# Contexts for statistics loaded by whole rows, raw columns read at a step of twelve, ternary weights among the last expert rounds

## The chip, the cores and the metric

The kernel runs on one core of one Trainium2 chip. The metric is the device time of one execution in microseconds. A core has TensorE (PE, with its weight loads as PEld), VectorE (DVE), ScalarE (ACT) and GpSimd (POOL), a sequencer for transfers (SP, with its queue SPq), and 16 DMA engines that move data between the memory outside (HBM) and the memory of the core, which has 128 partitions.

## What is computed

Two layers, each of an attention of 56 tokens in each of 8 batches over a context of 1500 rows of 128 columns, and of a feed-forward part. Layer 0 has a mixture of eight experts behind its attention. Layer 1 normalises the context's rows first, by mean and variance of each row, and its feed-forward part has ternary weights.

```python
x = x + tanh(g_xattn[0]) * L0_xattn(layernorm(x), ctx)          # 16 heads of 8
x = x + tanh(g_ffn[0]) * L0_experts(layernorm(x))               # 8 experts, each over all tokens, the winner's result is kept
x = x + tanh(g_xattn[1]) * L1_xattn(layernorm(x), ctx)          # cn = layer_norm(ctx); k, v = split(cn @ Wkv); 16 heads of 64
x = x + tanh(g_ffn[1]) * L1_bitlinear(layernorm(x))             # weights rounded to -1, 0, 1 times a scale

def weight_quant(w):
    scale = 1.0 / clip(mean(abs(w)), 1e-05)
    return clip(round(w * scale), -1, 1) / scale
```

The softmax of an attention is a sum over all 1500 rows, so the order in which rows are taken has no meaning, if keys, values and the statistics of a row go together.

## The kernel before

The program is written engine by engine, with semaphores between them; each engine runs its list in the order in which it is written. There are three stages. The first attention (to about 221 us) goes through the eight batches, 24 places a batch. The experts follow: 16 rounds, eight on the row tiles 0 to 2 (rounds 0 to 7, 336 tokens) and eight on row tile 3 (rounds 8 to 15, 112 tokens). In round `r` TensorE makes the up products of expert `r`, transposes the weighted tokens of the next, and makes the down products of expert `r - 1` (`down`), which wait until VectorE has added the expert before (`expert_added`, from `add_expert`). Last comes the second attention, from about 312 us, again in eight steps, with keys and values of context `b + 2` made in step `b`.

Keys and values of a context in layer 1 are made in three chunks (kind "C" in `item`): TensorE multiplies 125 raw rows at a time, held transposed in `xT` (128 columns in the partitions, 1500 rows in a row), with the weights `wkv`; the 125 rows are the stationary operand, a weight load. VectorE then scales each row by its reciprocal deviation (`stb`), and all that follows keeps that order: row `t * 125 + p` lies in tile `t`, partition `p`.

The statistics need the same contexts with rows in the partitions. They are loaded by the view `ctx_h`, 125 partitions with twelve rows each (`ctxN` for contexts 0 to 3, `QS` for 4 to 7, two buffers each). `stats1(b, k)` makes them on VectorE: twelve operations over 128 columns, then five small ones over the twelve tiles; GpSimd takes the root (`context_rstd`). Context 0's stand at the end of the first attention, those of contexts 1 to 7 in the rounds 0 to 7, so many a round as `STATS_BY_ROUND` says. A load into a buffer waits on the issuing queue until the statistics of the context that lay there are taken: context 2 for context 0's, context 3 for context 1's, 6 for 4's, 7 for 5's. Behind context 7 the weights `bw1`, `bw2` of the last part are issued, then the raw context 2 and others.

`attended(1)` adds the attention's result to the tokens of row tile 3 and stands ahead of round 0 on VectorE.

The ternary weights (`weight_means`, `weight_scales`, `ternary`) are made on VectorE behind the rounds, between the chunks of context 2 and the first queries of the second attention. TensorE sums the means over partitions in bank 1 (`wmean_done`), and its first query product waits until that is read (`wmean_read`).

In the names of the rows `mx`, `mxc` are maxima of scores, `moe` the experts' sum, `values` the keys and values of layer 1.

Of the kernel before, what the change touches and what calls it, by code (L numbers as in the profile page):

```python
# [20 lines left out]
B, S, D = 8, 56, 128  # L21
NK = 1500
H = 16
KT, NT = 125, 12
# [6 lines left out]
CH, NCH = 500, 3  # L31
# [20 lines left out]
RSTD_TILE = 2  # L52
RING_S, RING_P, RING_OWN = 3, (8, 12), 6
FREE_ACC = 8
STATS_BY_ROUND = (8, 15, 15, 11, 9, 10, 14, 9)
KV_WEIGHTS_AT = (8, 12, 17)
NEAR_OUT_AT, NEAR_X_AT = (13, 14, 15), 17
NEAR_Z_AT, NEAR_LOGITS_AT, NEAR_BEST_AT, NEAR_WEIGHED_AT = (0, 2, 3), (4, 5, 7), 8, (18, 21, 23)
FIRST_STATS_AT = 11
FAR_OUT, FAR_Z, FAR_LOGITS, DISPATCH, BIAS = 0, 2, 3, 4, 5  # L60
CONTEXT0_IN, T0_BANKS = (7, 8, 9), (5, 2, 3)
ROUNDS = 2 * NE
TAKEN_LATER, HIGH_LATER, LOW_LATER = 1, 3, 4
# [135 lines left out]
def build(nc, t, out):  # L199
    ctx = ExitStack()  # L200
    with ctx:
# [217 lines left out]
        A0, A1 = attention_sems(0), attention_sems(1)  # L419

        block = ctx.enter_context(nc.Block())
        ctx_h = t["ctx_1024"].rearrange("b (t p) d -> b p t d", t=NT)
        NCONST, NW, NMOE, NX, NBC = [0], [0], [0], [0], [0]
        counts = {"k_in": 0, "w_in": 0, "moe_in": 0, "x_in": 0, "v_in": 0}

# [265 lines left out]
        def _(v):  # L691
# [176 lines left out]
            def weight_scales():  # L868

                v.wait_ge(E["wmean_done"], 1)  # L870
                link(nc.vector.tensor_scalar(wqs[:, 2:4], bank[1][:, 0:2], 1.0 / (D * FF), EPS, ALU.mult, ALU.max), "wmean_read")
                link(nc.vector.reciprocal(wqs[:, 4:6], wqs[:, 2:4]))

            def ternary(k):
# [283 lines left out]
            def tokens_added(part):  # L1158
# [9 lines left out]
                link(last, "expert_added")  # L1168
                statistics(x, ts, 1.0 + EPS, EPS * EPS)

            attended(1)
            logits, best, second, winner = routing(1)
            parts = iter([(b, k) for b in range(1, B) for k in range(NT + 1)])
            for r in range(ROUNDS):
                part, e = divmod(r, NE)
                if e == BIAS + 1:
                    add_bias(part)
                if r < NE:
                    for _ in range(STATS_BY_ROUND[r]):
                        stats1(*next(parts))  # L1180
                if r in CONTEXT0_IN:
                    item(A1, L1, "C", r - CONTEXT0_IN[0], 7, 0, 0)
                if r == FAR_LOGITS:
                    logits()
                elif r == FAR_LOGITS + 1:
                    best()
                elif r == FAR_LOGITS + 2:
                    second()
                    winner()
                if e == NE - 1:  # L1190
                    tokens_added(part)
                else:
                    add_expert(r)
                if r == FAR_OUT:
                    normalised(x, z, 2, PARTS[1])
                if r - 1 in CONTEXT0_IN:
                    low_half(0, r - 1 - CONTEXT0_IN[0])
                if r == NE + 1:
                    v.wait_ge(E["xw_ready"], NE)
                    normalised(x, z, 3, PARTS[0])  # L1200

            for c in range(NCH):
                item(A1, L1, "C", c, C1_SECOND[c], 1, 1)
# [4 lines left out]
            for c in range(NCH):  # L1208
                item(A1, L1, "C", c, C1_SECOND[c], 2, 0)
            signal(nc.vector.tensor_scalar(nident, identb[0:64, 0:64], -1.0, None, ALU.mult), "nident_ready")  # L1210
            weight_means()
            for half in range(2):
                v.wait_ge(E["q1_first_hi"], half + 1)
                cols = slice(half * HALF, half * HALF + HALF)
                signal(nc.vector.tensor_tensor(QB[0:64, 0, cols], bank[2 + half][0:64, 0:HALF], QS[0:64, 0, cols], ALU.subtract),
                       "q1_first_lo")
            weight_scales()
            ternary(0)
            ternary(1)
            signal(nc.vector.memset(wqs[:, 7:8], -ROUND))  # L1220
            link(nc.vector.tensor_scalar(wqs[:, 6:7], wqs[:, 3:4], tgates[:, 3:4], None, ALU.mult))

            def query_low(h):

# [308 lines left out]
        def _(pe):  # L1533
# [8 lines left out]
            def item(A, L, kind, c, bk, after, b, par):  # L1542

                if after is not None:
                    need(pe, *released(A, L, after, after[2]))
                elif bk == FREE_ACC:
                    need(pe, A["normed"], b - (1 if kind == "V" else 2))
                elif kind in "CT":
                    need(pe, A["sum_rec"], 4 * (b - 2))
                if kind == "T":  # L1550
                    need(pe, A["klo_ready"], NCH * b + c + 1)
                    for k in range(TPC):
                        last = nc.tensor.transpose(key_rows(bk, kind, par)[:, k, :], split[:, c * TPC + k, :],  # L1553
                                                   identb[0:KT, 0:KT])
                    last.then_inc(A["tr_done"], 1)
                elif kind == "K":
                    if c == 0:
                        need(pe, A[f"ctx_in{par}"], ctx_count(b, par))
                    nc.tensor.matmul(side_bank(bk, kind, par)[:, 0:CH], wkT[:],  # L1559
                                     xT[:, par, c * CH:c * CH + CH], start=True, stop=True).then_inc(A["kproj"], 1)  # L1560
                elif kind in "CV":
                    if kind == "C" and c == 0:
                        need(pe, A[f"raw_in{par}"], 16 * (b // 2 + 1))
                    for k in range(TPC):
                        kk = (c * TPC + k) * KT
                        last = nc.tensor.matmul(side_bank(bk, kind, par)[0:KT, k * 128:k * 128 + 128], xT[:, par, kk:kk + KT],  # L1566
                                                wvT[:] if kind == "V" else wkv[:], start=True, stop=True)
                    last.then_inc(A["vproj"], 1)
                elif kind == "M":
                    rt, j = L.max_chunk(c, b)  # L1570
                    need(pe, A["max_taken"], L.nmax * b + c - 1)
                    if L.n == 1 and rt == 0:
                        need(pe, A["tr_evac"], NCH * b + j + 1)
                    if L.n == 0 and rt == 0:
                        need(pe, A["khi_ready"], NCH * b + j + 1)
                    rows, keys = slice(rt * L.rows, rt * L.rows + L.rows), slice(j * CH, j * CH + CH)
                    nc.tensor.matmul(bank[(c + par) % 2][:, 0:CH],  # L1577
                                     (QM if L.n == 0 else QS)[:, bass.ds(b, 1), rows].rearrange("p o n -> p (o n)"),
                                     khi[par][:, keys] if L.n == 0 else main_keys(b)[:, keys],
                                     start=True, stop=True).then_inc(A["max_scores"], 1)  # L1580
                elif kind == "R":

                    need(pe, A["max_block"], b + 1)
                    need(pe, A["normed"], b - 1)
                    for rt in range(L.tiles):
                        half, col = divmod(rt * L.rows, L.split)
                        last = nc.tensor.matmul((bank[7], acc_bank[par])[half][L.spare:L.spare + 32, col:col + L.rows],
                                                MB[0:L.rows, rt, :], identb[0:L.rows, 0:L.rows], start=True, stop=True,
                                                tile_position=(0, L.spare))
                        if col + L.rows == L.split or rt == L.tiles - 1:  # L1590
                            last.then_inc(A["max_row"], 1)
# [277 lines left out]
            for r in range(ROUNDS):  # L1869
# [19 lines left out]
                if e == DISPATCH:  # L1889
                    if part == 0:  # L1890
                        pe.wait_ge(E["logit_ready"], 2)
                    else:
                        pe.wait_ge(A1["v_ready"], NCH)
                    pe.wait_ge(E["winner_ready"], part + 1)
                    for k, i in enumerate(range(ts.start, ts.stop)):
                        last = nc.tensor.transpose(bank[7][0:NE, k * RT:k * RT + RT], sm[:, 7, i, :], ident[0:RT, 0:RT])
# [7 lines left out]
                if r in CONTEXT0_IN:  # L1904
                    c = r - CONTEXT0_IN[0]
                    if c == 0:
                        pe.wait_ge(E["bias_read"], 1)
                    item(A1, L1, "C", c, 7, ("C", c - 1, 0) if c else None, 0, 0)
            down(ROUNDS - 1)
            for c in range(NCH):  # L1910
                item(A1, L1, "T", c, T0_BANKS[c], None, 0, 0)
# [12 lines left out]
                item(A1, L1, "C", c, C1_SECOND[c], ("C", c, 1), 2, 0)  # L1924
            pe.wait_ge(E["expert_added"], ROUNDS)
            tokens(4, 1, bank[6])
            pe.wait_ge(A1["v_ready"], 3 * NCH)
            for c in range(NCH):
                item(A1, L1, "T", c, T1_SECOND[c], None, 1, 1)
            pe.wait_ge(E["wabs_ready"], 2)  # L1930
            done(nc.tensor.matmul(bank[1][:, 0:2], ones[:], wqs[:, 0:2], start=True, stop=True), "wmean_done")
            pe.wait_ge(E["zT_ready"], 5)

            def query(h):
# [15 lines left out]


            pe.wait_ge(E["nident_ready"], 1)
            pe.wait_ge(E["wmean_read"], 1)
            for kind, c in first_queries():
                if kind == "Q":
                    query(c)
                elif kind == "N":
                    negate(c)
                else:
                    rt, j = L1.max_chunk(c, 0)  # L1960
                    if j == 0:
                        pe.wait_ge(E["q1_first_hi"], 1 if rt < 3 else 2)
                    item(A1, L1, "M", c, None, None, 0, 0)
# [66 lines left out]
```

## Time and profile before

| | us |
|---|---|
| median of three runs | 616.14 (614.82 to 616.35) |
| the profiled execution | 614.59 |
| its span, first to last instruction | 613.0 |
| TensorE busy | 543.5 (89%) |
| VectorE busy | 462.8 (76%) |
| ScalarE busy | 330.2 (54%) |
| GpSimd busy | 205.5 (34%) |

The rows further down are from that one execution; its time is 1.6 us above its span. Busy shares are means over stages with different limits, so each step of the change is read in the stage where it stands. A line number is that of the kernel before.

### The profile page before, as it was taken

Reading aid. Unit: us, or ns where it says so; the run is one execution under the profiler, and the core shown is the slowest. Engines: PE = TensorE matmul, PEld = TensorE weight load, DVE = VectorE, ACT = ScalarE, POOL = GpSimd, SP = SyncE. Lnnn points to the kernel's source line nnn. Section 1 sums busy time; section 2 is a strip of 40 time slices with the busy share of each in tenths; the row PEclk is TensorE's granted clock in tenths of the full one; section 3 lists DMA queues with packets and bytes.
Section 4 is the critical chain, followed back from the end, with each engine's and each line's share of the span. In section 5 each row is a group of like instructions: output and inputs, shape, how many; then the busy total and the mean of one; then the engine's idle time right before and its main releaser. Section 6 shows DMA issues by size and latency. Waiting matters only on the chain.

```text
span 613.0 us, 12162 instructions
## 1 busy us (share of the span) xinstructions
PE 543.5 (89%) x4450; PEld 322.0 (53%) x4450; DVE 462.8 (76%) x1047; ACT 330.2 (54%) x724; POOL 205.5 (34%) x245
## 2 busy tenths in 40 slices
PE   4778899999999897789988999999999999899844
PEld 2336566677677676669943334443444353355333
DVE  4877778878875755767488697978888888656896
ACT  2435677776775875344535563646464645343414
POOL 1400000000000146443000747575757667544500
PEclk9879999999999999798979999999999999999885
DMA  5341513744668233043410000201100000000000
GB/s 142 81 120 33 134 56 79 196 121 77 192 166 180 84 101 101 27 112 91 110 63 0 2 14 0 65 17 47 46 19 0 14 1 14 1 2 0 1 1 15
DMA packets 40498, 38.63 MB, mean 63 GB/s; under 512 B 16784, under 2 KB 32504, under 8 KB 40440
## 3 DMA queue, kind: packets, MB, share of 16 engines
q1 hardware_dynamic: 40440, 37.87, 23.4%
q8 instruction: 35, 0.57, 0.4%
q14 instruction: 23, 0.19, 0.1%
HBM read 26.42 MB, written 0.23 MB: 43 GB/s over the span
## 4 chain that ended last, share of the span: by engine, by line
PE 44%; DVE 11%; DMA 2%; ACT 1%; issue 1%; POOL 0%; DVEq 0%; POOLq 0%; ACTq 0%
PE bank L1644 12%; PE bank L1614 6%; PE bank L1577 5%; PE bank L1616 5%; PE bank L1566 3%; DVE mxc L763 3%; PE bank L1864 2%; PE bank L1942 2%; DMA QS<-in_ctx 2%; PE bank L1979 1%; PE bank L1877 1%; DVE rsum L806 1%; PE bank L1655 1%; DVE st L827 1%; PE bank L1553 1%
## 5 line engine op out<-in xcount | busy, mean ns | idle before, releaser
L763 DVE TENSOR_REDUCE mxc<-bank 128x1 f32<-128x500 f32 x336 | 213.8, 667 | 70.1 <-PE bank L1577 67.1
L1380 ACT ACTIVATE P<-bank 125x448 f32<-125x448 f32 x240 | 122.4, 546 | 62.4 <-PE bank L1616 41.4
L435 POOL TENSOR_TENSOR partial<-w,partial 125x448 f32<-125x448 f32 x69 | 80.2, 1184 | 15.4 <-ACT w L1380 12.5
L654 POOL TENSOR_TENSOR MB<-mx,mmask 128x224 bf16<-128x224 f32 x16 | 9.6, 600 | 222.8 <-DVE mx L769 188.4
L1609 PE MATMUL bank<-QS,KS 128*128 128x224 bf16 x384 | 66.5, 265 | 4.6 <-ACT P L1380 3.1
L1614 PE MATMUL bank<-QS,KS 128*128 128x448 bf16 x192 | 68.5, 357 | 0.9 <-ACT QB L1308 0.9
L1616 PE MATMUL bank<-QB,KS 128*128 128x448 bf16 x192 | 68.0, 354 | 0.0
L1577 PE MATMUL bank<-KS,QS 128*128 128x500 bf16 x168 | 62.4, 379 | 4.4 <-DVE mxc L763 4.4
L1380 ACT ACTIVATE w<-bank 125x448 f32<-125x448 f32 x96 | 49.7, 546 | 28.2 <-PE bank L1616 27.2
L435 POOL TENSOR_TENSOR partial<-P,partial 125x448 f32<-125x448 f32 x39 | 48.5, 1250 | 4.0 <-ACT P L1380 2.6
L1609 PEld LDWEIGHTS bank<-QS,KS 128*128 128x128 bf16 x384 | 32.9, 100 | 29.3 <-ACT P L1380 10.1
L1864 PE MATMUL bank<-w,O 128*112 128x128 f32 x256 | 34.4, 293 | 11.6 <-DVE moe L1147 11.6
L1644 PE MATMUL bank<-P,values 125*64 125x448 f32 x192 | 43.1, 556 | 0.0
L1644 PE MATMUL bank<-w,values 125*64 125x448 f32 x192 | 42.6, 548 | 0.6 <-ACT w L1380 0.6
L1614 PEld LDWEIGHTS bank<-QS,KS 128*128 128x128 bf16 x192 | 18.8, 98 | 42.7 <-issue 21.4
L1577 PE MATMUL bank<-halves,QB 128*128 128x500 bf16 x84 | 32.5, 398 | 7.6 <-DVE mxc L763 7.1
L1632 PE MATMUL bank<-P,values 125*32 125x168 f32 (+1 forms) x1152 | 38.8, 263 | 0.0
L1864 PEld LDWEIGHTS bank<-w,O 128*112 128x112 f32 x256 | 32.2, 194 | 12.4 <-DVE moe L1147 12.4
L1577 PE MATMUL bank<-partial,QB 128*128 128x500 bf16 x84 | 32.0, 391 | 4.0 <-DVE mxc L763 4.0
L1632 PEld LDWEIGHTS bank<-P,values 125*32 125x32 f32 x1152 | 29.7, 109 | 10.2 <-issue 4.1
L1559 PE MATMUL bank<-xT,wkT 128*128 128x500 f32 x48 | 27.7, 662 | 7.3 <-DMA xT<-in_ctxT 7.3
L1461 ACT ACTIVATE O<-bank,b 128x336 f32<-128x336 f32 (+1 forms) x64 | 25.2, 448 | 16.2 <-PE bank L1877 15.8
(214 smaller groups left out, 918.9 us busy)
## 6 DMA issues: line engine op xcount, KB each, us to landing
xT<-in_ctxT SPq DMA_DIRECT2D x16, 750.0 KB, 4.4
KS<-halves SPq DMA_DIRECT2D x48, 93.8 KB, 2.7
KS<-partial SPq DMA_DIRECT2D x32, 93.8 KB, 2.4
ctxN<-in_ctx SPq DMA_DIRECT2D x4, 750.0 KB
QS<-in_ctx SPq DMA_DIRECT2D x4, 750.0 KB
w<-in_L_ffn_w SPq DMA_DIRECT2D x2, 1024.0 KB
KS<-O SPq DMA_DIRECT2D x16, 93.8 KB, 2.2
KS<-KS SPq DMA_DIRECT2D x8, 187.5 KB, 2.5
```

What stands on the lines that cost most here:

```text
L435: unit.tensor_tensor(SP[:, half, :], a, other, ALU.add).then_inc(A[f"sum{half}"], 1)
L763: nc.vector.tensor_reduce(mxc[:, rt * NCH + j:rt * NCH + j + 1], bank[(c + par) % 2][:, 0:CH], AX.X, ALU.max)\
L1380: nc.scalar.activation(probabilities(L, k), score_bank[k % RING_S][0:KT, 0:HALF], ACT.Exp, scale=scale)\
L1461: done(nc.scalar.activation(hT[:, r % 2, c, ts.start * RT:ts.stop * RT], bank[2 + c][:, 0:n], ACT.Relu, bias=b1[:, e, c:c + 1]), "hidden_r ...
L1559: nc.tensor.matmul(side_bank(bk, kind, par)[:, 0:CH], wkT[:], xT[:, par, c * CH:c * CH + CH], start=True, stop=True).then_inc(A["kproj"], 1)
L1577: nc.tensor.matmul(bank[(c + par) % 2][:, 0:CH], (QM if L.n == 0 else QS)[:, bass.ds(b, 1), rows].rearrange("p o n -> p (o n)"), khi[par][ ...
L1609: last = nc.tensor.matmul(dst[:, j * 224:j * 224 + 224], KS[:, par, g, keys], QS[:, bass.ds(b, 1), g * 224:g * 224 + 224].rearrange("p o n ...
L1614: nc.tensor.matmul(dst[:, 0:HALF], main_keys(b)[:, keys], QS[:, bass.ds(b, 1), cols].rearrange("p o n -> p (o n)"), start=True, stop=False)
L1616: last = nc.tensor.matmul(dst[:, 0:HALF], low_keys(b)[:, keys], QB[:, bass.ds(b, 1), cols].rearrange("p o n -> p (o n)"), start=False, sto ...
L1632: last = nc.tensor.matmul(acc_bank[par][32 * g:32 * g + 32, lo:lo + n_], VS0[:, par, t_, g, first:first + 32], probabilities(L, 2 * t_ + h ...
L1644: last = nc.tensor.matmul(acc_bank[par][rows, 0:n_], KV[:, 1 + b % 3, t_, :], p, start=(t_ == 0), stop=(t_ == NT - 1), tile_position=(0, L ...
L1864: last = nc.tensor.matmul(bank[6][0:RT, k * 128:k * 128 + 128], hT[:, r % 2, c, i * RT:i * RT + RT], w2[:, e, c, :], start=(k == 0 and c = ...
```

## The change

There are three edits.

The view `ctx_h` takes twelve adjacent rows into a partition: row `p * 12 + t` lies in partition `p`, tile `t`. A load then has one piece of 6,144 adjacent bytes for each of 125 partitions, where it had twelve pieces of 512. The raw columns of layer 1's chunks follow: tile `t` takes every twelfth column of `xT`, from column `t` on, as weights. In the first attention (kind "V") the order stays.

The statistics of context 1 stand ahead of `attended(1)`; those of the others are spread more evenly over the rounds.

The ternary weights move from behind the rounds into the rounds of row tile 3: the two reductions to round 8, scale and first weight to round 10, the second to round 12, a last product to round 13. Their sum over partitions goes to bank 7, behind round 9's down product; the dispatch transposes of round 12, in the same bank, wait until it is read. The transposes of context 1, the first query and the first maxima wait for less, or later.

```diff
-STATS_BY_ROUND = (8, 15, 15, 11, 9, 10, 14, 9)
+STATS_AHEAD, STATS_BY_ROUND = NT + 1, (9, 11, 11, 9, 9, 10, 11, 8)
+MEANS_AT = 8
...
-        ctx_h = t["ctx_1024"].rearrange("b (t p) d -> b p t d", t=NT)
+        ctx_h = t["ctx_1024"].rearrange("b (p t) d -> b p t d", t=NT)
...
-                link(nc.vector.tensor_scalar(wqs[:, 2:4], bank[1][:, 0:2], 1.0 / (D * FF), EPS, ALU.mult, ALU.max), "wmean_read")
+                link(nc.vector.tensor_scalar(wqs[:, 2:4], bank[7][:, 0:2], 1.0 / (D * FF), EPS, ALU.mult, ALU.max), "wmean_read")
...
+            parts = iter([(b, k) for b in range(1, B) for k in range(NT + 1)])
+            for _ in range(STATS_AHEAD):
+                stats1(*next(parts))
             attended(1)
...
+                if r == MEANS_AT:
+                    weight_means()
+                elif r == MEANS_AT + 2:
+                    weight_scales()
+                    ternary(0)
+                elif r == MEANS_AT + 4:
+                    ternary(1)
+                elif r == MEANS_AT + 5:
+                    signal(nc.vector.memset(wqs[:, 7:8], -ROUND))
+                    link(nc.vector.tensor_scalar(wqs[:, 6:7], wqs[:, 3:4], tgates[:, 3:4], None, ALU.mult))
...
-            weight_means()
...
-            weight_scales()
-            ternary(0)
-            ternary(1)
...
+                    in_order, by_rows = xT[:, par].rearrange("d (t p) -> d t p", t=NT), xT[:, par].rearrange("d (p t) -> d t p", t=NT)
                     for k in range(TPC):
-                        kk = (c * TPC + k) * KT
-                        last = nc.tensor.matmul(side_bank(bk, kind, par)[0:KT, k * 128:k * 128 + 128], xT[:, par, kk:kk + KT],
+                        last = nc.tensor.matmul(side_bank(bk, kind, par)[0:KT, k * 128:k * 128 + 128],
+                                                (in_order if kind == "V" else by_rows)[:, c * TPC + k],
                                                 wvT[:] if kind == "V" else wkv[:], start=True, stop=True)
...
-                        pe.wait_ge(A1["v_ready"], NCH)
+                        pe.wait_ge(E["wmean_read"], 1)
...
+                if r == MEANS_AT + 2:
+                    pe.wait_ge(A1["v_ready"], NCH)
+                    pe.wait_ge(E["wabs_ready"], 2)
+                    done(nc.tensor.matmul(bank[7][:, 0:2], ones[:], wqs[:, 0:2], start=True, stop=True), "wmean_done")
...
-            pe.wait_ge(A1["v_ready"], 3 * NCH)
             for c in range(NCH):
+                if c == NCH - 1:
+                    pe.wait_ge(A1["v_ready"], 2 * NCH + 1)
                 item(A1, L1, "T", c, T1_SECOND[c], None, 1, 1)
-            pe.wait_ge(E["wabs_ready"], 2)
-            done(nc.tensor.matmul(bank[1][:, 0:2], ones[:], wqs[:, 0:2], start=True, stop=True), "wmean_done")
...
-            pe.wait_ge(E["wmean_read"], 1)
...
+                    if c == 0:
+                        pe.wait_ge(A1["v_ready"], 3 * NCH)
```

VectorE from the end of the first attention to the third expert, before. BN_STATS are the twelve operations of a context, whose five small steps are left out; L890 is `attended(1)`, L1145 and L1147 add the experts.

```order
L799 TENSOR_TENSOR O<-bank,rsum 128x4x56
L890 TENSOR_TENSOR moe<-bank,bo_bc 112x128
...
L827 BN_STATS st<-ctxN 125x6 x8
L1145 TENSOR_SCALAR moe<-bank,sm 112x128 x3
...
L827 BN_STATS st<-ctxN 125x6 x10
L1147 SCALAR_TENSOR_TENSOR moe<-bank,sm,moe 112x128 x3
...
L827 BN_STATS st<-ctxN 125x6 x12
L1147 SCALAR_TENSOR_TENSOR moe<-bank,sm,moe 112x128 x3
```

The same place on VectorE after the change, with line numbers one higher:

```order
L800 TENSOR_TENSOR O<-bank,rsum 128x4x56
L828 BN_STATS st<-ctxN 125x6 x12
...
L891 TENSOR_TENSOR moe<-bank,bo_bc 112x128
...
L828 BN_STATS st<-ctxN 125x6 x9
L1146 TENSOR_SCALAR moe<-bank,sm 112x128 x3
...
L828 BN_STATS st<-ctxN 125x6 x7
L1148 SCALAR_TENSOR_TENSOR moe<-bank,sm,moe 112x128 x3
L828 BN_STATS st<-ctxN 125x6 x5
...
L1148 SCALAR_TENSOR_TENSOR moe<-bank,sm,moe 112x128 x3
```

Context 1's twelve stand ahead of `attended(1)` now, and the first operations of context 3 ahead of the second expert's addition instead of the third's.

VectorE from the chunks of context 2 to the first maximum of the second attention, before (L753 are the chunks, L1210 the negated identity, L1215 the low halves of the first queries):

```order
L753 SCALAR_TENSOR_TENSOR values<-bank,stb,bkv 125x2x64 x12
L1210 TENSOR_SCALAR P<-identb 64x64
L866 TENSOR_REDUCE wqs<-bw 128x1 x2
L1215 TENSOR_TENSOR QB<-bank,QS 64x448 x2
L871 TENSOR_SCALAR wqs<-bank 128x2
...
L882 TENSOR_SCALAR bw2t<-bw 128x512
...
L763 TENSOR_REDUCE mxc<-bank 128x1
```

And after (L1234 is the low half of a later query):

```order
L754 SCALAR_TENSOR_TENSOR values<-bank,stb,bkv 125x2x64 x12
L1223 TENSOR_SCALAR P<-identb 64x64
L1227 TENSOR_TENSOR QB<-bank,QS 64x448 x2
L764 TENSOR_REDUCE mxc<-bank 128x1 x3
L1234 TENSOR_TENSOR QB<-bank,QS 64x7x56
```

What stood between them is in the rounds 8 to 13.

TensorE in round 10 to 12 after the change, with the semaphores that it waits for (L1920 is the sum of the means, L1885 the up products, L1727 the next tokens' transpose, L1904 the dispatch transpose, L1872 the down products):

```order
L1920 MATMUL bank<-wqs,ones 128x2 [waits wabs_ready,v_ready_1]
L1885 MATMUL bank<-partial,w 128x112 [waits hidden_ready,xwT_ready]
...
L1727 MATMUL bank<-ident,halves 128x112 [waits xwT_ready,xw_ready]
L1872 MATMUL bank<-w,O 112x128 [waits hidden_ready,expert_added]
...
L1904 MATMUL bank<-ident,sm 8x112 [waits winner_ready,wmean_read]
```

Before, the sum stood behind the transposes of context 1, ahead of the first query (L1942):

```order
L1553 MATMUL bank<-identb,values 128x125 [waits klo_ready_1,v_ready_1]
...
L1553 MATMUL bank<-identb,values 128x125 [waits klo_ready_1]
...
L1931 MATMUL bank<-wqs,ones 128x2 [waits wabs_ready]
L1942 MATMUL bank<-zT,wq 128x392 [waits wmean_read,tr_evac_1,nident_ready,zT_ready]
L1577 MATMUL bank<-KS,QS 128x500 [waits tr_evac_1,q1_first_hi]
```

It is gone from there, and the first query's wait for the means with it.

## Rows read from the trace of the kernel before

**Rows 1.** TensorE's timeline, 216 to 335: start us, us, engine, line, operation, shapes, count

```profile
230.25 2.79 PE L1864 MATMUL bank<-w,O 128*112 128x128 f32 x24
...
235.54 2.79 PE L1864 MATMUL bank<-w,O 128*112 128x128 f32 x24
...
249.18 4.85 PE L1864 MATMUL bank<-w,O 128*112 128x128 f32 x24 [8.10 <-DVE moe L1147]
...
275.99 4.38 PE L1864 MATMUL bank<-w,O 128*112 128x128 f32 x24 [2.24 <-DVE moe L1147]
...
309.90 0.83 PE L1553 MATMUL bank<-identb,values 125*128 125x125 bf16 x12 [1.50 <-DVE values L753]
...
312.49 1.64 PE L1942 MATMUL bank<-zT,wq 128*128 128x392 f32 x2 [0.85 <-DVE wqs L871]
...
318.25 0.82 PE L1942 MATMUL bank<-zT,wq 128*128 128x392 f32 x2
...
332.15 0.82 PE L1942 MATMUL bank<-zT,wq 128*128 128x392 f32 x2
```

**Rows 2.** VectorE's timeline, 205 to 335; in brackets the idle time before and its releaser

```profile
222.80 0.29 DVE L890 TENSOR_TENSOR moe<-bank,bo_bc 112x128 f32<-112x128 f32 x1 [1.52 <-PE bank L1844]
...
227.90 0.87 DVE L1145 TENSOR_SCALAR moe<-bank,sm 112x128 f32<-112x128 f32 x3 [2.01 <-PE bank L1864]
...
245.91 2.44 DVE L827 BATCH_NORM_STATS2 st<-ctxN 125x6 f32<-125x128 f32 x12 [7.54 <-DMA ctxN<-in_ctx]
...
306.65 3.19 DVE L753 SCALAR_TENSOR_TENSOR values<-bank,stb,bkv 125x128 f32<-125x128 f32 x12 [1.50 <-issue]
...
309.84 1.26 DVE L866 TENSOR_REDUCE wqs<-bw 128x1 f32<-128x512 f32 x2
...
312.27 0.17 DVE L872 RECIPROCAL wqs<-wqs 128x2 f32<-128x2 f32 x1
...
315.67 0.68 DVE L763 TENSOR_REDUCE mxc<-bank 128x1 f32<-128x500 f32 x1
```

**Rows 3.** Chain of work that ended last, in order of time: start us, us, what

```profile
261.80 12.40 DMA QS<-in_ctx
...
299.48 2.63 PE bank L1566 x24
...
466.27 0.87 PE bank L1566 x8
```

**Rows 4.** Stretches: us, busy of PE, PEld, DVE, ACT, POOL, granted clock, DMA share, GB/s

```profile
199.00:203.00 4.00, 3.05 (x52) 1.94 (x54) 1.52 (x9) 3.60 (x9) 1.84 (x6) 1.00 0.82 325
218.00:238.00 20.00, 19.99 (x154) 16.55 (x147) 15.02 (x52) 13.46 (x34) 10.61 (x20) 1.00 0.36 103
249.20:253.90 4.70, 4.70 (x25) 4.68 (x26) 3.26 (x18) 1.08 (x4) 3.19 (x6) 0.57 0.00 0
312.50:318.20 5.70, 5.70 (x10) 2.46 (x11) 4.27 (x10) 1.43 (x4) 0.00 (x0) 0.51 0.53 170
457.69:487.20 29.51, 29.00 (x167) 13.18 (x164) 25.11 (x49) 15.94 (x32) 19.76 (x17) 1.00 0.04 7
```

**Rows 5.** The issuing queue's timeline, 205 to 335: loads of contexts

```profile
213.99 0.28 SPq L553 DMA_DIRECT2D ctxN<-in_ctx  x1
...
216.40 10.76 SPq L558 DMA_DIRECT2D QS<-in_ctx  x2
...
230.09 4.92 SPq L553 DMA_DIRECT2D ctxN<-in_ctx  x1
...
255.55 6.51 SPq L558 DMA_DIRECT2D QS<-in_ctx  x2
```

**Rows 6.** Groups by line and form: busy us, mean ns of one, idle before

```profile
L1566 PEld LDWEIGHTS bank<-wkv,xT 128*125 128x125 f32 x192 | 23.6, 190 | 3.3 <-DVE rsum L806 1.4 <-DVE values L753 0.9
...
L842 DVE TENSOR_TENSOR partial<-st 125x12 f32<-125x12 f32 x8 | 1.5, 184 | 0.3
...
L843 DVE TENSOR_TENSOR partial<-partial 125x12 f32<-125x12 f32 x8 | 1.4, 172 | 0.3
```

More of the change, by code:

```diff
@@ L1169, in tokens_added @@
                 statistics(x, ts, 1.0 + EPS, EPS * EPS)
+            parts = iter([(b, k) for b in range(1, B) for k in range(NT + 1)])
+            for _ in range(STATS_AHEAD):
+                stats1(*next(parts))
             attended(1)
             logits, best, second, winner = routing(1)
-            parts = iter([(b, k) for b in range(1, B) for k in range(NT + 1)])
             for r in range(ROUNDS):
@@ L1216, in _ @@
                        "q1_first_lo")
-            weight_scales()
-            ternary(0)
-            ternary(1)
-            signal(nc.vector.memset(wqs[:, 7:8], -ROUND))
-            link(nc.vector.tensor_scalar(wqs[:, 6:7], wqs[:, 3:4], tgates[:, 3:4], None, ALU.mult))
             def query_low(h):
```

## The prediction

> **What bounds the kernel now.** I read the chain of work that ended last first, then the timelines of TensorE, VectorE and the issuing queue between 205 and 335 us, then stretches by busy time. The reader is to see that TensorE, which is all but full in the attention steps, loses time at three places between the two attentions. It waits 8.1 us for an expert's sum on VectorE [rows 1], and VectorE is late because it stood 7.5 us before the statistics of context 3, whose load had not landed [rows 2]. Later the chain itself holds 12.4 us of a load of a context [rows 3], and down product 7 starts late. Third, at the entry to the second attention, TensorE stops for 1.5 us up to 309.9, and starts its first query product only at 312.49, behind the reduction of the ternary weights [rows 1, 2]. After a pause the engine runs on at the low level: its granted clock is 0.57 in 249.2 to 253.9 and 0.51 in 312.5 to 318.2, so much of that work ran at 1.2 GHz, against 1.00, 2.4 GHz, in the full stretches [rows 4].
>
> The loads that are late go over the issuing queue in order: context 2 at 213.99, contexts 4 and 5 from 216.40, context 3 at 230.09, context 6 at 255.55 and 7 behind it [rows 5]. In this stretch the transfers keep 0.36 of the 16 engines busy at 103 GB/s, while the raw contexts, of 128 rows, move with 0.82 at 325 GB/s [rows 4].
>
> **The change part by part.**
>
> *Whole rows.* A load is 768,000 bytes. Between the issue at 213.99 [rows 5] and VectorE's start at 245.91 [rows 2] four of them landed: with 1.5 us for the first start and the last landing, 7.6 us each. The change keeps 125 partitions and leaves one piece of 6,144 bytes for each instead of twelve of 512. I take it that a load stays on the same third of the engines, 5 of 16, since the number of rows doesn't change. One full engine moves 325 / 0.82 / 16 = 24.8 GB/s with long pieces [rows 4]; five of them take 768,000 B / 124 GB/s = 6.2 us, and I take 6.1. Bounds: 7.6 us, if the piece's size does nothing, and 1.9 us, if all 16 take part. The Trainium skill speaks against the gain: DMA: Bandwidth & Descriptors, Specifications, puts the smallest transfer for line rate at 512 B, which the old pieces have; by that rule a load would stay as it is, and the time is that of the second rival.
>
> *Statistics of context 1 ahead.* Twelve operations (2.44 us for x12 [rows 2]) and five small steps (some 0.2 us each with their gaps [rows 6]) stand now behind the last scaling, which ends at 221.3, ahead of the far tokens' sum. VectorE is idle there for 1.5 us, up to 222.80 [rows 2]; the 3.6 us end at 224.9, so the sum comes 2.1 us later, and with nine operations where eight stood the first expert's sum begins at 228.3 instead of 227.90 [rows 2]. It ends 1 us before its reader, the down product at 230.25 [rows 1], could start: this costs nothing. What it buys is the issue of context 3, which waits for it: 223.8 instead of 230.09. It doesn't shorten the queue ahead, where contexts 2, 4 and 5 are still in flight. Context 3 is readable at 213.99 + 1.5 + 4 x 6.1 = 239.9 instead of 245.9.
>
> But the flatter plan asks for context 3 a round earlier, before the second expert's sum, not the third's. Seven operations (1.4) and the sum (0.87 [rows 2]) end at 242.1; TensorE, which has reached down product 2 at 235.5 [rows 1], waits 6.6 us, and I give its 24 matmuls 4.9 us, as after the 8.1 us pause [rows 1]. From there a round takes 5.3 us (235.54 less 230.25 [rows 1]), some 0.5 more in the two with dispatch and bias, less after the first: down products 3 to 7 end at 252.2, 257.7, 263.5, 268.5 and 273.0. Context 6 is asked for at 249.4 and lands near 257.6, context 7 at 259 and near 267 (1.5 us and the transfer, and 0.5 for a queue that has run empty). Their first uses stand at 259 and 267, so the second pause goes. Before, down product 7 ran from 275.99 for 4.38 [rows 1], to 280.2 with the overlap taken off: **-7.2 us**.
>
> *Ternary weights beside tile 3.* Two reductions (1.26) and ten small operations between 312.27 and 315.67 (3.4 us [rows 2]) move into rounds 8 to 13, where TensorE has one row tile instead of three, some 1.8 us a round, and VectorE about 1 us of work. With the context chunks round 8 comes to 3.1 us and round 10 to 2.6: **+0.7 us** by following both engines through; if nothing hid it, 4.7. TensorE's new wait for the means stands ahead of the dispatch transposes, with all later rounds queued behind; the value is read about 1 us before. The issue of both weights, behind context 7, moves to 259, long before 276.
>
> *Entry to the second attention.* The transposes of context 1 wait for one chunk of context 2 instead of three, and the first query no longer for the means. It then waits for the negated identity, which VectorE writes right behind the twelve operations that end at 309.8 [rows 2]: start at 310.0 instead of 312.49 [rows 1], **-2.5 us**. With a pause of only 1 us ahead I expect the high clock: the first three queries took 5.76 us (312.49 to 318.25) at 0.51, the next twelve 1.16 each (318.25 to 332.15) [rows 1, 4]: **-2.3 us**. Bounds: 0 to -2.3.
>
> *Columns by twelves.* Every context chunk of the second attention loads 4 x 125 columns as weights, now at a step of 48 bytes. No row shows TensorE reading so. A chunk is eight pairs of load and matmul in 0.87 us [rows 3], 109 ns a pair, though a load alone shows 190 ns [rows 6]: they overlap, with little to spare. Lower bound: 0; the same elements are read, so I exclude a gain. Upper bound: on VectorE the small step that reads two operands at a step of 24 bytes takes 184 ns and the one on adjacent elements 172, for 12 elements [rows 6], 1.0 ns each: 125 ns on a load, 1.0 us on a chunk. Of 24 chunks 15 stand in attention steps, where TensorE is busy 29.00 of 29.51 us [rows 4], and some 8 of the other 9 on the path (three of them are the 2.63 us of the chain at 299.48 [rows 3]): 0 to +23 us. I take **0**: this line's own load is the nearest row by engine and operation, and 12 ns between two small operations with different operands can be something else. It is the weakest number here.
>
> Sum: -7.2 + 0.7 - 2.5 - 2.3 = -11.3. The profiled execution took 614.59, so 603.3; it lies 1.5 below the median of the runs, 616.14, so **604.8** as a median. In the first attention I expect nothing from the shorter loads of contexts 0 and 1, whose data are first read at its end.
>
> **The rivals.**
> 1. *Strided columns cost.* A pair of 210 ns instead of 109 adds 0.8 us to a chunk, and 23 chunks 19 us: 624, slower. It decides from 11.3 / 23 = 0.49 us a chunk, 61 ns a pair. For it: VectorE's two rows; against it: they are small and on another engine. The same mechanism below 61 ns a pair gives 606 to 616. The Trainium skill has it as a rule: Advanced Engine Details and Errata, SBUF Cachelines, says that lines are 16 bytes and that a different line with each access brings a penalty; a step of 48 bytes does that. VectorE's rows agree in sign; no row shows it on TensorE.
> 2. *The piece's size does nothing.* Loads stay at 7.6 us; VectorE still waits up to 245.9, now before the second sum, and falls back by a round (5.3 us), which the end of the second pause returns: 0.5 us of gain up to down product 7, and with the other terms 611.5. For it: the third of the engines is busy throughout already [rows 4].
> 3. *All 16 engines take part.* Loads of 1.9 us: context 3 is there at 227, no pause is left, and rounds of 5.3 us run through: down product 7 ends near 265: 597. Against it: 125 rows in both.
>
> **How the numbers follow.** A difference under 0.3%, 1.8 us, can't be told from none here. My forecast (600 to 609) has 0.47; strided columns at over 61 ns a pair 0.30, below it 0.10; loads no faster 0.06; 16 engines 0.07. Faster by over 0.3%: 0.47 + 0.06 + 0.07 and 0.06 of the partial case, less 0.06 for sums that miss, 0.60. Within: 0.10. Slower: 0.30. The range takes in the strided case up to its middle, 624, and reaches down to 598, short of the third rival; above lie some 0.13, below some 0.06.
>
> **What would show it.** Weight loads of the context chunks at 190 ns and a step of 29.5 us: no stride cost; near 290 ns and 32 us: the first rival. DMA share: a third with more GB/s, not three times the share. VectorE's wait for context 3 before the second sum, ending near 239.9, and none for contexts 6 and 7. The first query some 10 us before 312.49, at a clock near 1.00. The forecast is wrong if a pair takes over 170 ns, or if VectorE with the ternary work is what down products 9 to 14 wait for.

## The result, and the profile after

The changed kernel takes **631.11 us** as a median of four runs (628.95 to 632.20), beside 615.74 for the kernel before on the same chip: a ratio of 1.0267, 95% interval 1.0234 to 1.0299. It is slower by 15.4 us, and the prediction of 604.8 with a range up to 624 missed it. The first rival, strided columns, is what happened, at more than its own price.

| | before | after |
|---|---|---|
| median, us | 615.74 | 631.11 |
| span of the profiled execution, us | 613.0 | 627.4 |
| weight load of a context chunk, mean ns | 190 | 363 |
| first query product of the second attention starts, us | 312.49 | 311.19 |
| from there to the end, us | 300.51 | 316.21 |

Lines 1566 and 1614 of before are 1573 and 1622 of after, the down products' line 1864 is 1872, the queries' 1942 is 1953. The groups by line and form of after answer to [rows 6]: busy us, mean ns of one, and the idle time before.

```profile
L1573 PE MATMUL bank<-wkv,xT 128*125 128x128 f32 x192 | 53.5, 425 | 0.0
L1573 PEld LDWEIGHTS bank<-wkv,xT 128*125 128x125 f32 x192 | 52.0, 363 | 2.3 <-DVE rsum L807 1.4
L1573 PE MATMUL bank<-wvT,xT 128*125 128x128 f32 x192 | 24.6, 273 | 0.0
L1573 PEld LDWEIGHTS bank<-wvT,xT 128*125 128x125 f32 x192 | 24.2, 188 | 0.8 <-issue 0.4
```

One line of code makes both pairs of rows. The first attention (`wvT`) still reads adjacent columns, and its loads take 188 ns. The second (`wkv`) reads at a step of 48 bytes, and its loads went from 190 to 363. The chain that ended last gives the price on the path; the rows that answer to [rows 3] are these (start us, us, what).

```profile
221.44 16.40 DMA ctxN<-in_ctx
...
240.21 4.57 PE bank L1872 x24
...
266.82 2.10 PE bank L1573 x8
...
293.57 6.33 PE bank L1573 x24
```

The wait for context 3 is still on the chain, and a slow down product behind it; in place of the second wait for a context in [rows 3] chunks stand there. A chunk of eight pairs takes 2.10 us where it took 0.87, so a pair takes 263 ns and not 109; three chunks take 6.33 and not 2.63. That is 1.23 us a chunk, 29.5 us on TensorE for all 24. The stretch of one attention step, from one context's first chunk to the next one's, shows where it lands. It answers to the last row of [rows 4]: us, busy time of PE, PEld, DVE, ACT and POOL, granted clock, DMA share, GB/s. A row of the stretch from 245 to 290 stands behind it.

```profile
440.41:473.46 33.05, 32.54 (x166) 16.71 (x165) 25.22 (x49) 16.05 (x33) 19.78 (x18) 1.00 0.10 30
...
245.00:290.00 45.00, 44.80 (x320) 40.84 (x320) 35.33 (x150) 24.82 (x77) 16.13 (x34) 1.00 0.36 94
```

TensorE is idle for 0.51 us of a step, as before, and a step is 33.05 us where it was 29.51: nothing hides what is added to it. The second row shows that the other end of the change did its work. Behind one pause TensorE is busy for 44.80 of 45 us at a granted clock of 1.00, where it was busy for 37.08 us of the same stretch before, at 0.89. TensorE's timeline (start, us, line, in brackets the idle time before) answers to [rows 1], VectorE's to [rows 2], and the issuing queue's to [rows 5].

```profile
240.21 4.57 PE L1872 MATMUL bank<-w,O 128*112 128x128 f32 x24 [6.69 <-DVE moe L1148]
...
269.74 2.78 PE L1872 MATMUL bank<-w,O 128*112 128x128 f32 x24
...
311.19 0.90 PE L1953 MATMUL bank<-zT,wq 128*128 128x392 f32 x2 [0.64 <-DVE P L1223]
```

```profile
219.00 2.41 DVE L828 BATCH_NORM_STATS2 st<-ctxN 125x6 f32<-125x128 f32 x12
...
237.93 1.45 DVE L828 BATCH_NORM_STATS2 st<-ctxN 125x6 f32<-125x128 f32 x7 [8.57 <-DMA ctxN<-in_ctx]
```

```profile
211.80 0.28 SPq L554 DMA_DIRECT2D ctxN<-in_ctx  x1
214.21 0.75 SPq L559 DMA_DIRECT2D QS<-in_ctx  x2
221.44 0.26 SPq L554 DMA_DIRECT2D ctxN<-in_ctx  x1
247.19 10.22 SPq L559 DMA_DIRECT2D QS<-in_ctx  x2
```

VectorE now waits before the second sum; TensorE pauses for 6.69 us ahead of down product 2; product 7 starts without a wait at 269.74, where it started at 275.99. Everything from the end of the first attention on stands some 2.2 us earlier than before (the first issue at 211.80 and not 213.99). At least half of that isn't the change. Down product 0 started anywhere from 222.9 to 225.9 in the profiled executions of before, after and the first seven experiments, and in two with the same code up to there (before, and the second experiment) at 225.08 and 223.95. These two differ in the granted clock of the first 100 us, 0.93 and 0.95; after has 0.95 too. What makes the last microsecond is not shown.

### The profile page after: what moved, and what is told of

It reads as the page before. It is cut to its first block, busy times and chain, and to the rows that moved or that the text cites. A ratio compares the mean times of both kernels' runs of the same rounds, so it can differ in the third digit from the quotient of the medians.

```text
span 627.4 us, 12161 instructions
## 1 busy us (share of the span) xinstructions
PE 564.6 (90%) x4450; PEld 346.4 (55%) x4450; DVE 461.7 (74%) x1047; ACT 330.7 (53%) x724; POOL 206.1 (33%) x245
## 4 chain that ended last, share of the span: by engine, by line
PE 72%; DVE 17%; ACT 4%; issue 4%; DMA 3%; POOL 0%; ACTq 0%; DVEq 0%; POOLq 0%
PE bank L1652 12%; PE bank L1573 11%; PE bank L1585 10%; DVE mxc L764 6%; PE bank L1622 6%; PE bank L1640 5%; PE bank L1624 5%; PE bank L1617 5%; PE bank L1872 4%; PE bank L1566 3%; DMA ctxN<-in_ctx 3%; PE bank L1885 2%; ACT P L1387 2%; PE bank L1953 2%; PE bank L1991 1%
## 5 line engine op out<-in xcount | busy, mean ns | idle before, releaser
L1573 PE MATMUL bank<-wkv,xT 128*125 128x128 f32 x192 | 53.5, 425 | 0.0
L1573 PEld LDWEIGHTS bank<-wkv,xT 128*125 128x125 f32 x192 | 52.0, 363 | 2.3 <-DVE rsum L807 1.4
L1468 ACT ACTIVATE O<-bank,b 128x336 f32<-128x336 f32 (+1 forms) x64 | 25.5, 447 | 30.0 <-PE bank L1885 29.5
L1872 PE MATMUL bank<-w,O 128*112 128x128 f32 x256 | 32.5, 283 | 7.4 <-DVE moe L1148 7.4
```

The source lines that it names most:

```text
L1468: done(nc.scalar.activation(hT[:, r % 2, c, ts.start * RT:ts.stop * RT], bank[2 + c][:, 0:n], ACT.Relu, bias=b1[:, e, c:c + 1]), "hidden_r ...
L1872: last = nc.tensor.matmul(bank[6][0:RT, k * 128:k * 128 + 128], hT[:, r % 2, c, i * RT:i * RT + RT], w2[:, e, c, :], start=(k == 0 and c = ...
```

## The experiments

The theory after this reading: the step of 48 bytes costs all of the loss, and the rest of the change gains what was predicted. The rival: TensorE's loads are slow for another reason, such as transfers that now land beside them. Each kernel was run beside the kernel before on the same chip, so its ratio is the measure; the medians of before lay between 613.3 and 615.7.

**Adjacent columns again, all else kept.** The transposed contexts are prepared in the order in which the chunks read them.

```diff
-(in_order if kind == "V" else by_rows)[:, c * TPC + k],
+in_order[:, c * TPC + k],
-    arrays["ctxT"] = np.ascontiguousarray(arrays["ctx_1024"].transpose(0, 2, 1))
+    rows = arrays["ctx_1024"].reshape(B, 125, NT, 128)
+    arrays["ctxT"] = np.ascontiguousarray(rows.transpose(0, 3, 2, 1)).reshape(B, 128, 125 * NT)
```

> The changed kernel with the step of 48 bytes taken out of TensorE's reads: the transposed contexts are stored with column t*125+p for row p*12+t, so that a chunk reads 4 x 125 adjacent columns again; loads by whole rows, statistics order and ternary place stay. Theory (the step costs): weight loads of the context chunks fall from 363 to 190 ns, a chunk of eight pairs from 2.10 to 0.87 us, an attention step by 3 x 1.23 = 3.7 us; 24 chunks give back 29.5 us at most and 27 if two stand beside waits: 602 to 604. Rival (the weight loads are slow for another reason, such as the raw contexts that land at other times, and the step is innocent): the loads stay near 363 ns and the time near 631.

Measured: 604.75 us, a ratio of 0.984 (0.9809 to 0.9871). The groups by line and form:

```profile
L1573 PE MATMUL bank<-wkv,xT 128*125 128x128 f32 x192 | 25.0, 277 | 2.0 <-DVE values L754 2.0
L1573 PEld LDWEIGHTS bank<-wkv,xT 128*125 128x125 f32 x192 | 23.3, 188 | 4.7 <-DVE values L754 2.4 <-DVE rsum L807 1.4
```

The loads are back at 188 ns and the whole loss is gone. The step costs 1.0267 - 0.984 of 616 us, 26.3 us.

**The step alone, in the kernel before.**

```diff
-                        kk = (c * TPC + k) * KT
-                        last = nc.tensor.matmul(side_bank(bk, kind, par)[0:KT, k * 128:k * 128 + 128], xT[:, par, kk:kk + KT],
+                    in_order, by_rows = xT[:, par].rearrange("d (t p) -> d t p", t=NT), xT[:, par].rearrange("d (p t) -> d t p", t=NT)
+                        last = nc.tensor.matmul(side_bank(bk, kind, par)[0:KT, k * 128:k * 128 + 128],
+                                                (in_order if kind == "V" else by_rows)[:, c * TPC + k],
```

> The kernel before with one edit, the context chunks read their columns at a step of 12 (48 bytes); the rows then don't belong to the scales they meet, which is the part of the computation that is left wrong. Theory (the step costs, whatever else is changed): loads of 363 ns in place of 190, 24 x 1.23 = 29.5 us, less about 3 us for the two chunks that stand ahead of waits of 0.7 and 2.2 us: 641 to 645. Rival (the step is innocent): 616, loads of 190 ns.

Measured: 640.51 us, a ratio of 1.0428 (1.0391 to 1.0466), again 26.3 us, and 363 ns a load. Put in or taken out, the price is the same. The rival is out: here the raw contexts land as before.

**Whole rows alone**, with adjacent columns, and the old order and place of everything else.

```diff
-ctx_h = t["ctx_1024"].rearrange("b (t p) d -> b p t d", t=NT)
+ctx_h = t["ctx_1024"].rearrange("b (p t) d -> b p t d", t=NT)
```

(and the order of the transposed contexts as in the first experiment)

> The kernel before with the contexts loaded as twelve whole rows per partition, and the transposed contexts stored in the same order, so that TensorE reads adjacent columns; order of the statistics and place of the ternary weights as before. Theory (a load takes 6.15 us in place of 7.6, whatever the order): context 3, issued at 230.1, is readable near 240, where VectorE stands from 238.4; the pause of 8.1 us ahead of down product 2 shrinks to about 2, and the slow matmuls behind it go in part: 606 to 610. Rival (it needs the new order of the statistics to bring anything): 614 to 616.

Measured: 604.47 us, a ratio of 0.9835 (0.9803 to 0.9866). This one edit brings as much as the three together, though over 1 us of it comes by the clock near the end, which is read below where context 3 is asked for later still. TensorE's timeline has its pause, of 2.25 us, one down product later than after:

```profile
244.11 4.45 PE L1864 MATMUL bank<-w,O 128*112 128x128 f32 x24 [2.25 <-DVE moe L1147]
```

**The order of the statistics alone**, with loads in pieces of 512 bytes.

```diff
-STATS_BY_ROUND = (8, 15, 15, 11, 9, 10, 14, 9)
+STATS_AHEAD, STATS_BY_ROUND = NT + 1, (9, 11, 11, 9, 9, 10, 11, 8)
+            for _ in range(STATS_AHEAD):
+                stats1(*next(parts))
             attended(1)
```

> The kernel before with the statistics' order alone (context 1 ahead, the flatter plan by rounds), loads in pieces of 512 bytes. Theory (the order doesn't shorten the queue, and asks for context 3 a round earlier): VectorE waits up to about 246 before the second sum, TensorE pauses some 12 us there, falls back by a round of 5.3 us and gets it back at the contexts 6 and 7: 614 to 617. Rival (the order is what brings the gain): 608 to 610.

Measured: 616.39 us, a ratio of 1.0032 (1.0014 to 1.0051): it costs some 2 us. VectorE's and TensorE's timelines:

```profile
245.27 1.45 DVE L827 BATCH_NORM_STATS2 st<-ctxN 125x6 f32<-125x128 f32 x7 [15.57 <-DMA ctxN<-in_ctx]
```

```profile
247.54 4.99 PE L1866 MATMUL bank<-w,O 128*112 128x128 f32 x24 [13.05 <-DVE moe L1147]
```

Context 3 lands when the queue ahead lets it, and now it is wanted a round earlier.

**The ternary weights' move alone.**

```diff
+                if r == MEANS_AT:
+                    weight_means()
+                elif r == MEANS_AT + 2:
+                    weight_scales()
+                    ternary(0)
...
-            weight_scales()
-            ternary(0)
```

> The kernel before with the ternary weights' move alone. Theory (the move pays at the entry of the second attention and costs little beside tile 3): 1.8 us, the difference between the kernels with and without it in the way from down product 7 to the first query, 36.5 against 34.7 us, and up to 2.3 more if the first queries run at the high clock; the rounds 8 to 13 give back at most 0.7: 2 to 4 us under the kernel before, 610 to 614. Rival (the rounds of tile 3 pay what the entry gains): no change.

Measured: 610.85 us, a ratio of 0.9958 (0.9943 to 0.9973), 2.6 us. Its first query starts at 312.00, and at the high clock:

```profile
312.00 0.90 PE L1951 MATMUL bank<-zT,wq 128*128 128x392 f32 x2 [0.96 <-DVE P L1221]
```

**Whole rows and the ternary move, with the old order.** The first experiment's kernel with `STATS_BY_ROUND = (8, 15, 15, 11, 9, 10, 14, 9)` and nothing ahead.

> Whole rows, transposed contexts stored in the same order, the ternary weights' move, and the old order of the statistics. Theory (the new order costs 4.1 us between down products 0 and 7, 45.8 against 41.6 us, and the move brings 1.8): 1.8 under the kernel with the rows alone, 602 to 603. Rival (the order is free, and the difference was of two executions): as with all three edits, 604.7.

Measured: **601.04 us**, a ratio of 0.9799 (0.9775 to 0.9823). That is below both kernels, and 0.4% below the version with all three edits. The two intervals still overlap, but the traces agree: from the start of down product 0 to that of 7 it takes 41.12 us here and 45.77 with the new order, and the two kernels differ in nothing else.

**Context 3 asked for a round later still.**

```diff
-STATS_BY_ROUND = (8, 15, 15, 11, 9, 10, 14, 9)
+STATS_BY_ROUND = (8, 15, 3, 14, 13, 13, 13, 12)
```

> As the last, with a plan of the statistics that asks for context 3 a round later still, (8, 15, 3, 14, 13, 13, 13, 12). Theory (context 3 lands near 240, so VectorE doesn't wait for it, TensorE loses neither the 2.25 us ahead of down product 3 nor the 1.7 us of slow matmuls behind): 4 us less, 598 to 599. Rival (contexts 6 and 7 are then issued later and their waits take the place): 602 to 603.

Measured: 601.23 us, a ratio of 0.9802 (0.9778 to 0.9826): no gain over the last, neither as the theory nor as its rival had it. The pause ahead of down product 3 is gone, and the first query starts at 299.88 in place of 301.02. Waits of 0.42 and 1.03 us before products 6 and 7 take a part of it; at 560 it is still 0.9 us ahead. The rest is lost to the clock. The stretches of the last kernel and of this one, at the end of the second attention:

```profile
560.40:563.00 2.60, 1.55 (x7) 0.84 (x8) 2.36 (x6) 0.89 (x2) 0.37 (x1) 1.00 0.02 6
```

```profile
560.40:563.00 2.60, 2.56 (x7) 1.39 (x8) 2.27 (x4) 0.89 (x2) 0.00 (x0) 0.50 0.02 6
```

Behind a pause of 2.5 us that both have, the one goes on at 2.4 GHz and the other at 1.2, and 1.2 us go. That is one execution of each. Every kernel here has this pause. Over the 4 us behind it the granted clock is 1.00 in after, with the rows alone and in the last kernel; it is 0.57 in before, 0.73 in the first experiment, 0.60 with the order alone, 0.58 with the ternary move alone and 0.60 here. So the rows alone and the last kernel hold a gain, 1.2 to 1.5 us by estimate from their stretches, that before and the first experiment lack and that comes by this clock. What decides it there stays open.

**How far apart may columns be?** The three chunks of each context read at three different steps, in two kernels.

```diff
+elif c == 0:
+    cols = xT[:, par, o:o + KT * 2].rearrange("d (p s) -> d s p", s=2)[:, 0]
+    last = nc.tensor.matmul(bank_k, cols, wkv[:], start=True, stop=True)
...
```

> The kernel before, where the first, second and third chunk of each context load their 125 columns at a step of 2, 3 and 4 elements (8, 12 and 16 bytes); which columns are read is left wrong. Now 190 ns at step 1 and 363 at step 12. Theory A (what counts is how many 16-byte lines 125 columns touch: 32, 63, 94 and 125 at steps 1 to 4, and 125 at any more): loads of 247, 305 and 363 ns. Theory B (any step over 1 costs the whole): 363 in all three. Theory C (it grows with the step): 206, 221 and 237.

> As with steps 2, 3 and 4 (loads of 195, 258 and 323 ns there), now 6, 8 and 12 elements, 24, 32 and 48 bytes; which columns are read is left wrong. Theory A (a price of some 2.6 ns for each 16-byte line touched, 125 lines from step 4 on; 323 ns is the whole): 323, 323 and, to be explained apart, 363. Theory C, for steps beyond 4 (it goes on growing with the distance, 40 ns in 8 elements): 333, 343 and 363.

Measured in one execution each, 623.43 and 637.09 us. The groups by line and form, of the first kernel (steps 4, 3 and 2 from the top) and of the second (12, 8 and 6):

```profile
L1576 PEld LDWEIGHTS bank<-wkv,xT 128*125 128x125 f32 x64 | 15.3, 323 | 1.0 <-DVE values L753 0.5
...
L1573 PEld LDWEIGHTS bank<-wkv,xT 128*125 128x125 f32 x64 | 11.8, 258 | 0.5
...
L1570 PEld LDWEIGHTS bank<-wkv,xT 128*125 128x125 f32 x64 | 8.1, 195 | 1.4 <-DVE rsum L806 1.4
```

```profile
L1576 PEld LDWEIGHTS bank<-wkv,xT 128*125 128x125 f32 x64 | 17.5, 363 | 0.8 <-DVE values L753 0.3
...
L1573 PEld LDWEIGHTS bank<-wkv,xT 128*125 128x125 f32 x64 | 15.6, 328 | 1.7 <-DVE values L753 1.2
...
L1570 PEld LDWEIGHTS bank<-wkv,xT 128*125 128x125 f32 x64 | 14.5, 310 | 1.4 <-DVE rsum L806 1.4
```

A step of 8 bytes is all but free (195 ns), 12 bytes cost 258, 16 cost 323, and 24 and 32 (310 and 328) cost no more than 16; 48 bytes cost 363. No theory of the first run had all of it: A put 247 at 8 bytes, B and C fall at once. In the second run theory A, 323 for 24 and 32 bytes, comes within 13 ns, and C, 333 and 343, does not. A picture fitted behind the runs is 2.6 ns for each line of 16 bytes touched, hidden as long as that stays under 190 ns: 63 lines are 164 ns, 94 are 244, 125 are 325, and steps 2 to 8 come within 15 ns of it. The 40 ns more at 48 bytes fit nothing here and stay open.

**The moving side.**

```diff
-xT[:, par, c * CH:c * CH + CH], start=True, stop=True)
+xT[:, par].rearrange("d (p s) -> d s p", s=NCH)[:, c], start=True, stop=True)
```

> The kernel before, where the key projection of the first attention reads its moving operand, 500 columns of the transposed context, at a step of 3 elements (12 bytes); its keys then stand in another order than the values, which is left wrong. Now 48 matmuls with a median of 598 ns at step 1, 1.2 ns a column. Theory A (the moving side pays by the line as the loads do, 2.75 ns on 375 lines): 1,030 ns each. Theory B (its columns go slower than the lines come): some 600 ns, and 616 us in all.

Measured in one execution: 621.84 us, beside 614.32. The operation's durations (min, median, max ns), which had a median of 598:

```profile
L1559 PE MATMUL bank<-xT,wkT x48: 820/828/1173, 7.3 to 172.9; 128*128 128x500 f32 x48
```

Neither theory: 230 ns more on 500 columns. The moving side pays for a step of 12 bytes too, 0.46 ns a column against 0.55 on the loads (258 less 190, over 125).

## Why the prediction was wrong, point by point

A table of four stretches, each from the start of one product to the start of the next, from TensorE's timelines:

| kernel | down product 0 to 7 | to the chunks of context 1 | to the first query | to the end |
|---|---|---|---|---|
| before | 50.91 | 23.32 | 13.18 | 300.51 |
| after | 46.85 | 23.67 | 17.78 | 316.21 |
| after, adjacent columns | 45.77 | 23.95 | 10.72 | 299.45 |
| whole rows alone | 41.63 | 23.32 | 13.17 | 299.43 |
| order alone | 53.89 | 23.14 | 13.17 | 300.93 |
| ternary move alone | 51.76 | 24.19 | 10.71 | 297.90 |
| rows and ternary move | 41.12 | 24.19 | 10.71 | 298.28 |

- **The step that failed: columns by twelves, taken as 0.** It measured 1.23 us a chunk, 24.6 us between the traces of after with and without it and 26.3 by the ratios (the profiled execution of after, 628.95 us, is the fastest of its four). Its upper bound, 1.0 us a chunk from VectorE's two small steps, fell too: the load gained 173 ns and the pair 154, where the bound had 125. Two things went wrong in choosing. The nearest row by engine and operation was the same load *without* the step, so it held no evidence on the step at all; the only rows with a step in them, on VectorE, were set aside for their size. And the first rival's price, 101 ns more a pair, came inside this bound, though no row of TensorE held either of them. The point from which the step decides, 61 ns a pair, stands up: 9.8 us gained without it, against 26.3 lost by 154 ns, put it near 57 by estimate, and 154 is far beyond that.
- **The rule that spoke against the change held.** The Trainium skill, Advanced Engine Details and Errata, SBUF Cachelines, has lines of 16 bytes, and says that it takes at least two hits on a line to absorb the latency. The steps agree: two columns to a line (8 bytes) are all but free, one and a third cost 68 ns, one cost 133. At 48 bytes, still one column to a line, the cost is 173. Had the forecast gone by the first rival, 624 us, the sign would have been right.
- **Without that step the total holds, in part by luck.** The first experiment is the forecast's kernel: 604.75 us, or 0.984 of 616.14, 606.3 (604.4 to 608.2), beside 604.8. But in the traces the four stretches, which hold all the terms of the sum, give -8.0 of the -11.3. The rest of the span's -9.8 is an earlier end of the first attention, where the forecast expected nothing.
- **Whole rows: right in mechanism.** Four loads landed between the issue at 211.80 and 237.93, with 1.5 us for start and end 6.15 us each; forecast 6.1. The pause was 6.69 us (6.6), the slow product 4.57 (4.9), and no wait before product 7; VectorE itself still waits 0.66 us for context 7, which holds nothing up. The stretch from 218 to 238, which answers to [rows 4], shows how (us, busy times, granted clock, DMA share, GB/s):

```profile
218.00:238.00 20.00, 15.50 (x99) 12.42 (x97) 10.77 (x46) 12.51 (x32) 12.61 (x19) 0.97 0.30 125
```

The DMA engines' share stays near a third, 0.30 where it was 0.36, and they move 125 GB/s where it was 103, as the sign named ahead had it. But of the -7.2 not all arrives. In the first experiment product 7 starts 5.1 us earlier after product 0 and no longer runs slow, which saves 1.6 more; two chunks behind it then wait for VectorE, 0.83 and 1.13 us where one waited 0.74. At the chunks of context 1 the gain is 4.5 us, or 5.4 without the 0.9 that the third edit takes there. The rival that the size of the piece does nothing, and the rule of the Trainium skill behind it (DMA: Bandwidth & Descriptors, Specifications: 512 B for line rate), don't hold for this load: twelve times longer pieces made it faster by a fifth.
- **The order of the statistics was priced together with the rows, and that hid a loss.** That it shortens no queue and asks for context 3 a round earlier was seen; that it should then be dropped was not worked out. Alone it costs 2 us. With whole rows and the ternary move the stretch of the down products is 45.77 us with it and 41.12 without.
- **Ternary weights beside tile 3, +0.7:** 24.19 us against 23.32 in both pairs of kernels that differ by this edit alone, +0.87; down product 12 now waits 0.2 us for VectorE. **Entry, -2.5:** 10.71 against 13.17 and 13.18 in the same pairs, -2.5. Both are close to the forecast, and that edit alone brings 2.6 us of time, a part of which is the clock of the next point.
- **The clock at the entry, -2.3: gained and in part given back.** The queries run at the high level in after (1.00 from 311 to 317). But so they do with the rows alone, where TensorE still waits for the means: the edit isn't what decides it. And in after, in the first experiment and with the rows alone the pause behind the queries, of 2.15 us, is followed by the low level, which wasn't so before. The stretch behind it, of before and of the first experiment:

```profile
335.00:340.00 5.00, 2.96 (x18) 1.40 (x18) 1.58 (x4) 2.81 (x6) 1.07 (x2) 1.00 0.02 5
```

```profile
325.00:330.00 5.00, 4.07 (x13) 1.47 (x13) 1.26 (x2) 2.80 (x6) 1.12 (x1) 0.66 0.02 5
```

From the first query to the first chunk of the next context it takes 63.52 us before, 62.16 in the first experiment and 63.92 with the rows alone: 1.4 us are left of the 2.3, or nothing. With the ternary move alone, where the clock stays high behind the queries too, it is 60.84, a gain of 2.7. The last column of the table also holds the clock near the end that the late context 3 showed.
- **The tests named ahead told it at once:** loads near 290 ns and a step of 32 us were to show the first rival, and 363 and 33.05 came. A pair was to stay under 170 ns, and took 263. The first query was to start some 10 us before 312.49; it does so by 8.7 in the first experiment, at 303.75.

## What to carry to other kernels

An edit that makes a load cheaper by changing which rows stand together changes the step of every later reader; count those readers first, and look at how full their engine is. Here 26 us on a full TensorE paid for some 9 us on a transfer, and preparing the other copy of the data in the matching order gave the 9 us without the 26. Where no row shows an operation as the change will run it, a row of the same operation without the new trait is no bound. And when a change has several edits on one queue, price each with the others left out: the one that only moved work cost time.

## What the runs showed of the hardware that was not expected

- TensorE's load of 125 fp32 columns: 190, 195, 258, 323, 310, 328 and 363 ns at steps of 4, 8, 12, 16, 24, 32 and 48 bytes. It is all but free at 8 bytes, near 320 from 16 to 32, and dearer again at 48.
- The moving operand pays as well: 598 to 828 ns for 500 columns at a step of 12 bytes.
- The overlap of load and matmul doesn't cover it: a load longer by 173 ns made a pair longer by 154.
- Loads of 768,000 bytes took 6.15 us in pieces of 6,144 bytes and 7.6 us in pieces of 512, with about a third of the DMA engines' time in use in both.
- A saving of about a microsecond moved the later work in time, and a pause of 2.5 us that had been followed by the high clock was followed by the low one, 1.00 against 0.50; the saving was gone. That is one execution of each of two kernels.
